# Layer 1's windowed attention: the sums of softmax weights move from VectorE to identity products on TensorE

## The chip, the cores and the metric

One Trainium2 chip, one of its cores. The metric is the device time of one execution in microseconds; shown are the median and the range of three executions, and one further execution was taken with the profiler.

## The reference, cut to what matters

The program is four layers, each an attention-like part and a feed-forward part, over 32 sequences of 256 rows with 128 channels, all in float32. The change touches the attention part of layer 1 only. There, every row t looks at a window of 32 keys (itself and the 31 rows before it), in 16 heads of 8 channels:

```python
delta = min(HORIZON, Tx)                          # 32
val_win = _windows(val, delta)
...
logits = bond_logits - damage * 10.0
logits = jnp.where(cmask[None, None], logits, -jnp.inf)
weights = jax.nn.softmax(logits, axis=-1)         # over the 32 keys
out = jnp.einsum('bntd,bntde->bnte', weights, val_win)
```

`bond_logits` and `damage` come out of two exact-gelu networks that are evaluated for each of the 32 offsets, with 16 hidden channels a head; they are the bulk of the work. What matters here is the denominator of the softmax: for each row and head, the sum of 32 exponentials.

## The kernel before, in words

`bond_attn_stage` runs layer 1's attention in 16 turns. A turn takes two sequences, that is four tiles of 128 rows (`T = 4`, 512 columns in transposed form). The hidden channels are taken in two halves of 8 heads, so a turn has 16 batches `b` of 4 offsets each (`BATCHES = 16`, half 0 is b = 0 to 7, half 1 is b = 8 to 15). For each batch

- VectorE adds shifted windows into `bond[b % 4]` (L1721) and `dmg[b % 4]` (L1725), 2048 elements a partition each;
- ScalarE applies gelu to both in place (L1990, L1994);
- TensorE multiplies them by small weights into `pBond` and `pDmg` (L1899), and after every fourth batch ScalarE copies a run out of PSUM (`copy_run`, L1982 and L1983).

The rest of a turn's attention is done one turn late, in places between the batches of the next turn, written out by hand as constants. In the list below, `last` is the previous turn. Each engine has its own program order and the engines meet through semaphores only.

- `logits` on TensorE at b = 0 and 1 turns the copied runs around into the four PSUM banks `p1` to `p4`.
- `softmax` on VectorE at b = 3 subtracts the highest logit of each row and head (L1662, L1664) and writes `weight`, laid out `[P, T, H, K]`: for one tile and head the 32 keys lie next to each other.
- `exps` on ScalarE after batch 3 takes the exponentials of `weight` in place (L1955).
- `totals` on VectorE at b = 4 (`TOTALS_AT`) waits for them, sums over the keys (a reduce over 2048 elements a partition into 64, L1672) and takes the reciprocal in place (L1674).
- `weigh_window` on VectorE at b = 5 to 12, one piece each (a tile has two pieces of 16 keys), multiplies a window of values, loaded by DMA, by the weights (L1682) into one of two buffers `prod`. It waits until TensorE has used the piece two before.
- `sum_window` on TensorE at b = 4 to 11, one piece each, adds up a piece's 16 keys in `p4` by 16 products with the identity (L1809).
- `scale_sums` on VectorE at b = 14 waits for all eight pieces and multiplies `p4` by `total` (L1691). After it come a transpose (L160), the output projection (L1825) and, at the next turn's b = 0 and 1, `result` (L1697) and the residual.

Between these stand the next turn's preparations: on TensorE `linear` of half 1 at b = 3, 4, 5 (L1875 to L1887), `rows` of the next turn at b = 6 (L160, L1836), `linear` of half 0 of the next turn at b = 8, 9, 10; on VectorE row statistics at b = 5 (L108), normalisation at b = 6 (L117), `difference` at b = 8 (L1706), `values` at b = 15 (L1712). On TensorE, within one b, the order is: the batch (L1899), `logits`, `linear` of half 1, `rows`, `sum_window`, `linear` of half 0, `values` and `transpose_out`, `project_out`. On VectorE it is: the two additions, `softmax`, `totals`, `weigh_window`, `scale_sums`, `result`, residual, statistics, normalisation, `difference`, `values`.

`p1`, `p2` and `p3` are the PSUM banks that `linear`, `rows`, `logits` and `project_out` share; `p3` has no writer between the last step of `linear` for half 1 (b = 5) and the first step of `linear` for the next turn's half 0 (b = 8). `Chain.link` makes an engine wait for the end of its own instruction. Turn 0 has no previous turn. After the last turn the same steps run for it once more with nothing beside them (the tail). `Fori` is the loop over turns 1 to 14 (2 to 14 on VectorE), its body written once.

Of the kernel before, what the change touches and what calls it, by code (L numbers as in the profile page):

```python
# [1472 lines left out]
def bond_attn_stage(nc, core, W):  # L1473
# [9 lines left out]
    T = 4  # L1483
# [10 lines left out]
    with ExitStack() as ctx:  # L1494
# [50 lines left out]
         bond_in, dmg_in, bond_act, dmg_act, bond_used, dmg_used, run_in_psum, run_copied, logits_in_psum, below_ready,  # L1545
         exp_ready, o_ready, oT_in_psum, oT_ready, y_in_psum, y_read) = (S.sem(s) for s in (
             "weights_in", "pad_ready", "setup_psum", "setup_ready", "pad_stored", "mean_in_psum", "diff_ready",
             "lin_in_psum", "lin_ready", "val_in_psum", "val_ready", "val_stored", "window_in0", "window_in1",
             "window_used", "prod_ready", "prod_used", "sums_in_psum", "bond_in", "dmg_in", "bond_act", "dmg_act",
             "bond_used", "dmg_used", "run_in_psum", "run_copied", "logits_in_psum", "below_ready", "exp_ready",  # L1550
             "o_ready", "oT_in_psum", "oT_ready", "y_in_psum", "y_read"))
        window_in = (window_in0, window_in1)
# [6 lines left out]
        SOFTMAX_AT = (3, 3)  # L1559
        EXP_AT, TOTALS_AT = 3, 4  # L1560
        LIN_1_AT = (3, 4, 5)
        WINDOWS_FROM = 5
        SUMS_FROM = 4
# [28 lines left out]
        with nc.Block() as block:  # L1592
# [46 lines left out]
            def _(eng):  # L1639
# [30 lines left out]
                def totals(i):  # L1670
                    eng.wait_ge(exp_ready, i + 1)
                    chain.link(eng.tensor_reduce(total[:, :].rearrange("p (t h) -> p t h", t=T),  # L1672
                                                 weight[:, :, :, :], AX.X, ALU.add))
                    chain.link(eng.reciprocal(total[:, :], total[:, :]))  # L1674

                def weigh_window(i, piece):

                    t, k = piece // 2, piece % 2
                    eng.wait_ge(window_in[k], i * (16 * T) + 16 * (t + 1))
                    eng.wait_ge(prod_used, i * PIECES + (piece + 1))  # L1680
                    wgt = weight[:, t, :, k * RUN:(k + 1) * RUN].rearrange("p h k -> p k h")
                    ins = eng.tensor_tensor(prod[k][:, :, :].rearrange("p k (h e) -> p k h e", h=H),  # L1682
                                            window[k][:, :, :].rearrange("p k (h e) -> p k h e", h=H),
                                            wgt.unsqueeze(3).to_broadcast([P, RUN, H, P // H]), ALU.mult)
                    ins.then_inc(prod_ready, 1)
                    eng.wait_ge(prod_ready, i * PIECES + (piece + 1))
                    eng.sem_inc(window_used, 1)
# [107 lines left out]
            def _(eng):  # L1795
# [8 lines left out]
                def sum_window(i, piece):  # L1804
# [7 lines left out]
                    if piece == PIECES - 1:  # L1812

                        eng.wait_ge(prod_used, i * PIECES + (PIECES + 2))
                        eng.sem_inc(sums_in_psum, 1)

                def transpose_out(i):

                    S.transpose_rows(eng, i, 0, p1, o, o_ready, oT_in_psum)
# [69 lines left out]
                def turn(i, last, more):  # L1889
                    for b in range(BATCHES):  # L1890
# [23 lines left out]
                        if more and b == ROWS_AT:  # L1914
                            rows(i + 1, i)
                        if last is not None:
                            piece = piece_at(b, SUMS_FROM)
                            if piece is not None:
                                sum_window(last, piece)
                        if more and b in LIN_0_AT:  # L1920
                            linear(i + 1, 0, LIN_0_AT.index(b))
                        if b == PROJECT_AT:

                            eng.wait_ge(lin_ready, i * (HALVES * LIN) + (HALVES + (1 if more else 0)) * LIN)
# [16 lines left out]
                logits(S.turns - 1, S.turns, range(T))  # L1941
                eng.wait_ge(below_ready, 2 * S.turns - 1)
                for piece in range(PIECES):
                    sum_window(S.turns - 1, piece)
# [1389 lines left out]
```

## Time and profile before

| | us |
|---|---|
| median of three runs (lowest, highest) | 9041.93 (9040.33, 9042.94) |
| the profiled execution, its own time | 9040.63 |
| its span in the profile | 9038.9 |
| PE (TensorE matmul) busy | 7822.3 |
| DVE (VectorE) busy | 6543.7 |
| ACT (ScalarE) busy | 5590.6 |
| POOL (GpSimd) busy | 1518.1 |

The page gives the busy time of each engine over the whole span, then groups of instructions by line. In timelines, every row is the start, the length, the engine, the line, the operation with its output and inputs and their shapes, and how many instructions are merged into the row; in brackets stands how long the engine had been idle before it and what released it. PE are matmuls, PEld the loads of their weights. A float32 product is two matmul instructions. A matmul's length contains the time until its last result, so lengths of matmuls in a series overlap and the distance between two starts is what each costs.

### The profile page before, as it was taken

To read this page: it belongs to the slowest core of one execution; us is meant where nothing else is said; L and a number is where in the kernel's file an instruction comes from. 1 tells how busy PE (TensorE), PEld (TensorE's weight loads), DVE (VectorE), ACT (ScalarE), POOL (GpSimd) and SP (SyncE) were. 2 spreads that over 40 slices of the span, in tenths; PEclk is the share of its full clock that TensorE was granted. 3 is DMA by queue.
4 is the path that set the end of the run, shared out by engine and by line. 5 is a ranking of instruction groups with operands and counts; after the bars stand their busy time and mean duration, and the time that the engine had idled before them with its cause. 6 is when DMAs were issued, how large, how long until landed. Compare 5 with 4: busy or idle time off the path is not lost. (4 is left out here: it accounts for less than half of the span.)

```text
span 9038.9 us, 153236 instructions
## 1 busy us (share of the span) xinstructions
PE 7822.3 (87%) x53946; PEld 5545.3 (61%) x53946; DVE 6543.7 (72%) x12980; ACT 5590.6 (62%) x9939; POOL 1518.1 (17%) x1289
## 2 busy tenths in 40 slices
PE   6788777999897888888879999588888888889998
PEld 5666666666674544444457776466665666666666
DVE  7999999677566999999943333777764666666776
ACT  5777777788445888888824443255552555527885
POOL 0000000000121000100001111244440433310002
PEclk8889889999999999999989999799999999999999
DMA  1000000000000222222210000000000000000000
GB/s 32 0 0 0 0 0 0 2 0 0 10 0 17 77 77 77 81 81 82 86 62 0 0 0 2 7 1 0 0 0 11 0 0 0 0 4 6 0 0 22
DMA packets 54916, 166.39 MB, mean 18 GB/s; under 512 B 8362, under 2 KB 32000, under 8 KB 38016
## 3 DMA queue, kind: packets, MB, share of 16 engines
q1 hardware_dynamic: 54784, 164.65, 5.2%
q8 instruction: 81, 1.33, 0.1%
q14 instruction: 51, 0.42, 0.0%
HBM read 156.21 MB, written 8.42 MB: 18 GB/s over the span
## 5 line engine op out<-in xcount | busy, mean ns | idle before, releaser
L1990 ACT ACTIVATE l1a_bond<-l1a_bond,l1a_pos 128x512 f32<-128x512 f32 x1024 | 655.8, 718 | 139.7 <-DVE l1a_bond L1721 138.8
L857 ACT ACTIVATE l1f_hT<-l1f_pH,l1f_b 128x512 f32<-128x512 f32 x512 | 351.8, 687 | 503.9 <-PE l1f_pH L776 495.5
L395 DVE TENSOR_TENSOR_SCAN l0a_state<-l0a_decay,l0a_drive 128x1024 f32<-128x1024 f32 x256 | 584.3, 2282 | 34.0 <-ACT l0a_decay L581 34.0
L1721 DVE TENSOR_TENSOR l1a_bond<-l1a_a_bond,l1a_b_bond_in 128x2048 f32<-128x2048 f32 x256 | 585.0, 2285 | 22.6 <-DVE l1a_prod L1682 12.5
L711 DVE SCALAR_TENSOR_TENSOR l1f_r<-l1f_pY,l1f_gates,l1f_r 128x128 f32<-128x128 f32 x512 | 144.2, 345 | 622.6 <-PE l1f_pY L784 622.6
L2497 POOL TENSOR_TENSOR l2t_inv<-l2t_n,minus_half 128x16 f32<-128x16 f32 x128 | 420.0, 3281 | 1041.5 <-DVE l2t_n L2402 1041.2
L1725 DVE TENSOR_TENSOR l1a_dmg<-l1a_a_dmg,l1a_b_dmg 128x2048 f32<-128x2048 f32 x256 | 585.0, 2285 | 0.0
L1809 PEld LDWEIGHTS l1a_p<-l1a_prod,ident 128*128 128x128 f32 x4096 | 471.6, 193 | 165.0 <-DVE l1a_prod L1682 130.3
L494 PE MATMUL l0a_pY<-l0a_prod,ident 128*128 128x256 f32 x2048 | 563.7, 425 | 1.1 <-DVE l0a_prod L400 1.1
L1809 PE MATMUL l1a_p<-l1a_prod,ident 128*128 128x128 f32 x4096 | 489.4, 278 | 74.4 <-DVE l1a_prod L1682 70.0
L575 ACT ACTIVATE l0a_dta<-l0a_dt,l0a_floor,l0a_a_neg 128x255 f32<-128x255 f32 x1024 | 528.4, 590 | 3.6 <-DVEq L352 3.6
L784 PEld LDWEIGHTS l1f_pY<-l1f_w,l1f_hT 128*128 128x128 f32 x4096 | 473.8, 192 | 39.6 <-issue 39.2
L1994 ACT ACTIVATE l1a_dmg<-l1a_dmg 128x2048 f32<-128x2048 f32 x256 | 487.4, 1904 | 0.0
L784 PE MATMUL l1f_pY<-l1f_w,l1f_hT 128*128 128x128 f32 x4096 | 479.1, 275 | 0.0
L494 PEld LDWEIGHTS l0a_pY<-l0a_prod,ident 128*128 128x128 f32 x2048 | 425.6, 219 | 64.7 <-DVE l0a_prod L400 1.5
L776 PE MATMUL l1f_pH<-l1f_xT,l1f_w 128*128 128x512 f32 x1024 | 461.9, 596 | 0.0
L2597 PE MATMUL l2t_pO<-l2t_v,l2t_probT 128*128 128x65 f32 (+1 forms) x3072 | 393.8, 273 | 1.7
L1391 ACT ACTIVATE l3a_prob<-l3a_pS,l3a_floor 128x128 f32<-128x128 f32 (+1 forms) x1024 | 347.5, 425 | 73.6 <-DVE l3a_floor L1100 73.0
L1391 ACT ACTIVATE l0t_prob<-l0t_pS,l0t_floor 128x128 f32<-128x128 f32 (+1 forms) x1024 | 346.5, 421 | 75.2 <-DVE l0t_floor L1100 74.8
L2597 PEld LDWEIGHTS l2t_pO<-l2t_v,l2t_probT 128*128 128x128 f32 (+1 forms) x3072 | 371.9, 190 | 23.3 <-issue 14.6
L1899 PE MATMUL l1a_pBond<-l1a_bond,l1a_w_bond 128*32 128x512 f32 x2048 | 287.6, 635 | 107.3 <-ACT l1a_bond L1990 101.5
L2400 DVE TENSOR_REDUCE l2t_n<-l2t_sq 128x16 f32<-128x1024 f32 x128 | 155.4, 1214 | 292.5 <-ACT l2t_sq L2696 292.5
(475 smaller groups left out, 19188.4 us busy)
## 6 DMA issues: line engine op xcount, KB each, us to landing
l1a_window<-val_rows SPq DMA_DIRECT2D x128, 1024.0 KB, 4.7
val_rows<-l1a_val SPq DMA_DIRECT2D x32, 128.0 KB, 1.9
out<-rows SPq DMA_DIRECT2D x1, 4096.0 KB, 15.9
l1f_w<-L_ffn_W SPq DMA_DIRECT2D x1, 2048.0 KB
l2t_wqkv<-L_ffn_wqkv SPq DMA_DIRECT2D x2, 768.0 KB, 4.5
l0a_w_conv<-L_attn_conv_w SPq DMA_DIRECT2D x1, 1024.0 KB, 4.9
l0a_pick<-bc_pick SPq DMA_DIRECT2D x1, 1024.0 KB, 6.9
l0f_w<-L_ffn_w SPq DMA_DIRECT2D x1, 1024.0 KB, 6.6
```

The lines of the kernel that those rows point to most:

```text
L395: chain.link(eng.tensor_tensor_scan(out=state[k][:, :, :].rearrange("p g s -> p (g s)"), data0=decay[k][:, :, :].rearrange("p g s -> p (g ...
L494: ins = eng.matmul(pY[:, half, :], core.ident[:, :], prod[w % 2][:, g, :], start=(s == 0), stop=(s == STATES - 1))
L575: ins = eng.activation(dta[k][:, g, 1:SEQ], dt[n][:, half, 1:SEQ], ACT.Relu, bias=floor[:, 0:1], scale=a_neg[:, half, first + g:first + g ...
L776: eng.matmul(pH[k % 4][:, :], w1[:, e, c * P:(c + 1) * P], S.xT[0][:, :], start=True, stop=True).then_inc(h_in_psum, 1)
L784: ins = eng.matmul(pY[e % 2][:, t * P:(t + 1) * P], hT[e % 2][:, c, t * P:(t + 1) * P], w2[:, e * FC + c, :], start=(c == 0), stop=(c == F ...
L1391: ins = eng.activation(prob[u % 2][:, r, lo:hi], pS[:, r, lo:hi], ACT.Exp, bias=floor[u % 2][:, a, r:r + 1], scale=scale)
L1721: eng.tensor_tensor(bond[b % RING][:, :, :, :], windows_of(a_bond, b), b_bond_in[:, half, :, :].unsqueeze(1).to_broadcast([P, BATCH, SEQS, ...
L1725: eng.tensor_tensor(dmg[b % RING][:, :, :, :], windows_of(a_dmg, b), b_dmg[:, half, :, :].unsqueeze(1).to_broadcast([P, BATCH, SEQS, SEQ]) ...
L1809: ins = eng.matmul(p4[:, t * P:(t + 1) * P], core.ident[:, :], prod[k][:, j, :], start=(k == 0 and j == 0), stop=(k == 1 and j == RUN - 1))
L1990: ins = eng.activation(bond[b % RING][:, j, :, :], bond[b % RING][:, j, :, :], ACT.Gelu, bias=pos[:, k:k + 1])
L1994: eng.activation(dmg[b % RING][:], dmg[b % RING][:], ACT.Gelu).then_inc(dmg_act, 1)
L2597: ins = eng.matmul(pO[:, g, hh * (D + 1):(hh + 1) * (D + 1)], probT[u % 2][lo:P, b, r * P:(r + 1) * P], v[n][lo:P, kb, 4 * g + hh, :], sta ...
```

## The change

The sum over keys is taken off VectorE. A new function `sum_weights` on TensorE adds the 32 keys by 32 products of the identity with `weight[:, :, :, k]`, a moving operand of 64 columns (tile and head) that lie 32 elements apart, accumulated in the first 64 columns of `p3`. It is placed at b = 6 (`WEIGHTS_AT`), behind `rows` and ahead of `sum_window`. `totals` on VectorE moves from b = 4 to b = 8, ahead of `weigh_window`; it waits for the new sums, takes the reciprocal of the PSUM columns straight into `total`, and then tells TensorE through `totals_read` that `p3` is free. TensorE waits for that ahead of `linear` of half 0 at b = 8 and ahead of b = 13. The wait for the exponentials on VectorE moves into `weigh_window`'s first piece. In the tail, `sum_weights` stands ahead of the eight `sum_window`.

```diff
-         EXP_AT, TOTALS_AT = 3, 4
+         EXP_AT, TOTALS_AT = 3, 8
          LIN_1_AT = (3, 4, 5)
+         WEIGHTS_AT = 6
...
                 def totals(i):
-                    eng.wait_ge(exp_ready, i + 1)
-                    chain.link(eng.tensor_reduce(total[:, :].rearrange("p (t h) -> p t h", t=T),
-                                                 weight[:, :, :, :], AX.X, ALU.add))
-                    chain.link(eng.reciprocal(total[:, :], total[:, :]))
+                    eng.wait_ge(totals_in_psum, i + 1)
+                    chain.link(eng.reciprocal(total[:, :], p3[:, 0:T * H]))
+                    eng.sem_inc(totals_read, 1)

                 def weigh_window(i, piece):
                     t, k = piece // 2, piece % 2
+                    if piece == 0:
+                        eng.wait_ge(exp_ready, i + 1)
...
+                def sum_weights(i):
+
+                    eng.wait_ge(exp_ready, i + 1)
+                    out = p3[:, 0:T * H].rearrange("p (t h) -> p t h", t=T)
+                    for k in range(K):
+                        ins = eng.matmul(out, core.ident[:, :], weight[:, :, :, k], start=(k == 0), stop=(k == K - 1))
+                    ins.then_inc(totals_in_psum, 1)
...
+                        if last is not None and b == WEIGHTS_AT:
+
+                            eng.wait_ge(lin_ready, i * (HALVES * LIN) + HALVES * LIN)
+                            sum_weights(last)
                         if last is not None:
                             piece = piece_at(b, SUMS_FROM)
                             if piece is not None:
                                 sum_window(last, piece)
                         if more and b in LIN_0_AT:
+                            if last is not None and b == LIN_0_AT[0]:
+                                eng.wait_ge(totals_read, last + 1)
                             linear(i + 1, 0, LIN_0_AT.index(b))
                         if b == PROJECT_AT:
+                            if last is not None:
+                                eng.wait_ge(totals_read, last + 1)
...
                 eng.wait_ge(below_ready, 2 * S.turns - 1)
+                sum_weights(S.turns - 1)
                 for piece in range(PIECES):
                     sum_window(S.turns - 1, piece)
```

## Rows read from the trace of the kernel before

**Rows 1.** The page, busy time of each engine.

```profile
PE 7822.3 (87%) x53946; PEld 5545.3 (61%) x53946; DVE 6543.7 (72%) x12980; ACT 5590.6 (62%) x9939; POOL 1518.1 (17%) x1289
```

**Rows 2.** The tile total: ns min/median/max, first and last start.

```profile
L1672 DVE TENSOR_REDUCE l1a_total<-l1a_weight x16: 2277/2279/2286, 2959.0 to 4564.1; 128x64 f32<-128x2048 f32 x16
```

**Rows 3.** Busy time by stretch: one turn, and its middle.

```profile
core 0: us, PE busy (x) PEld busy (x) DVE busy (x) ACT busy (x) POOL busy (x), PEclk, DMA share, GB/s
3608.98:3717.37 108.39, 90.96 (x642) 52.89 (x642) 104.68 (x83) 87.07 (x108) 10.17 (x4) 0.97 0.22 80
...
3636.00:3672.00 36.00, 33.56 (x247) 22.29 (x249) 34.83 (x17) 22.75 (x30) 0.00 (x0) 1.00 0.43 159
```

**Rows 4.** Timeline of VectorE in one turn, b = 3 to 14.

```profile
3603.98 0.69 DVE L1664 TENSOR_TENSOR l1a_weight<-l1a_p,l1a_highest 128x512 f32<-128x512 f32 x1
...
3608.98 2.28 DVE L1672 TENSOR_REDUCE l1a_total<-l1a_weight 128x64 f32<-128x2048 f32 x1
...
3611.30 0.55 DVE L1674 RECIPROCAL l1a_total<-l1a_total 128x64 f32<-128x64 f32 x1
...
3611.97 2.29 DVE L1721 TENSOR_TENSOR l1a_bond<-l1a_a_bond,l1a_b_bond_in 128x2048 f32<-128x2048 f32 x1
...
3616.39 2.28 DVE L1682 TENSOR_TENSOR l1a_prod<-l1a_window,l1a_weight 128x2048 f32<-128x2048 f32 x1
...
3639.49 2.29 DVE L1682 TENSOR_TENSOR l1a_prod<-l1a_window,l1a_weight 128x2048 f32<-128x2048 f32 x1
...
3679.15 0.68 DVE L1691 TENSOR_TENSOR l1a_r<-l1a_p,l1a_total 128x512 f32<-128x512 f32 x1
```

**Rows 5.** Timeline of TensorE in the same turn, b = 4 to 11.

```profile
3616.27 1.02 PE L1881 MATMUL l1a_p<-l1a_disp,l1a_w_small 128*128 128x512 f32 x2
...
3618.72 3.84 PE L1809 MATMUL l1a_p<-l1a_prod,ident 128*128 128x128 f32 x32 [1.44 <-DVE l1a_prod L1682]
...
3626.17 1.02 PE L1886 MATMUL l1a_p<-l1a_state,l1a_w_small 128*128 128x512 f32 x2
...
3627.03 1.02 PE L1887 MATMUL l1a_p<-l1a_disp,l1a_w_small 128*128 128x512 f32 x2
...
3627.89 3.73 PE L1809 MATMUL l1a_p<-l1a_prod,ident 128*128 128x128 f32 x32
...
3631.55 1.06 PE L1899 MATMUL l1a_pBond<-l1a_bond,l1a_w_bond 128*32 128x512 f32 x8
...
3633.41 0.66 PE L160 MATMUL l1a_p<-ident,l1a_xn 128*128 128x128 f32 x4
...
3635.63 3.73 PE L1809 MATMUL l1a_p<-l1a_prod,ident 128*128 128x128 f32 x32
...
3641.83 3.84 PE L1809 MATMUL l1a_p<-l1a_prod,ident 128*128 128x128 f32 x32 [0.62 <-DVE l1a_prod L1682]
...
3649.35 3.84 PE L1809 MATMUL l1a_p<-l1a_prod,ident 128*128 128x128 f32 x32 [1.83 <-DVE l1a_prod L1682]
...
3673.47 3.83 PE L1809 MATMUL l1a_p<-l1a_prod,ident 128*128 128x128 f32 x32 [0.31 <-PE l1a_pDmg L1899]
```

**Rows 6.** Timeline of ScalarE in the same turn, the exponentials.

```profile
3604.70 1.91 ACT L1955 ACTIVATE l1a_weight<-l1a_weight 128x2048 f32<-128x2048 f32 x1 [1.84 <-DVE l1a_weight L1664]
```

**Rows 7.** Timeline of TensorE in other stages: series with few columns.

```profile
4707.38 0.95 PE L791 MATMUL l1f_pL<-l1f_router,l1f_xT_route 128*128 128x8 f32 x8
4708.19 3.82 PE L784 MATMUL l1f_pY<-l1f_w,l1f_hT 128*128 128x128 f32 x32
...
6013.40 1.08 PE L2597 MATMUL l2t_pO<-l2t_v,l2t_probT 128*128 128x65 f32 x8
```

**Rows 8.** The tile prod: weight loads and matmuls of the window sums.

```profile
L1809 PEld LDWEIGHTS l1a_p<-l1a_prod,ident x4096: 186/192/333, 2968.6 to 4602.5; 128*128 128x128 f32 x196
L1809 PE MATMUL l1a_p<-l1a_prod,ident x4096: 272/275/551, 2968.6 to 4602.6; 128*128 128x128 f32 x196
```

**Rows 9.** Timeline of the stage's tail, VectorE and TensorE.

```profile
4564.12 2.29 DVE L1672 TENSOR_REDUCE l1a_total<-l1a_weight 128x64 f32<-128x2048 f32 x1 [1.98 <-ACT l1a_weight L1955]
...
4569.47 24.43 PE L1809 MATMUL l1a_p<-l1a_prod,ident 128*128 128x128 f32 x192 [8.77 <-DVE l1a_prod L1682]
```

More of the change, by code:

```diff
@@ L1545, in bond_attn_stage @@
          bond_in, dmg_in, bond_act, dmg_act, bond_used, dmg_used, run_in_psum, run_copied, logits_in_psum, below_ready,
-         exp_ready, o_ready, oT_in_psum, oT_ready, y_in_psum, y_read) = (S.sem(s) for s in (
+         exp_ready, totals_in_psum, totals_read, o_ready, oT_in_psum, oT_ready, y_in_psum, y_read) = (S.sem(s) for s in (
              "weights_in", "pad_ready", "setup_psum", "setup_ready", "pad_stored", "mean_in_psum", "diff_ready",
@@ L1550, in bond_attn_stage @@
              "bond_used", "dmg_used", "run_in_psum", "run_copied", "logits_in_psum", "below_ready", "exp_ready",
-             "o_ready", "oT_in_psum", "oT_ready", "y_in_psum", "y_read"))
+             "totals_in_psum", "totals_read", "o_ready", "oT_in_psum", "oT_ready", "y_in_psum", "y_read"))
         window_in = (window_in0, window_in1)
```

## The prediction

> **What bounds the kernel now.** I began with the page's busy shares [rows 1]: no engine is full over the whole program, so one stage has to be read by itself. The sums of softmax weights appear 16 times, between 2959 and 4564 us [rows 2]. Then busy time by stretch [rows 3]: in one turn of that stage (108.39 us, reduce to reduce) VectorE works 104.68 us, TensorE 90.96, ScalarE 87.07. VectorE is the bound, so its time is worth its full length if no wait replaces it. But from 3636 to 3672 us TensorE works 33.56 of 36 us: it has almost no room in the middle of the turn, just where the change puts work.
>
> Last I laid VectorE's order [rows 4] beside TensorE's [rows 5] in the turn between 3604 and 3680 us. The reader should see two lines that start from the same event, the end of the softmax subtractions at about 3604.7. VectorE runs nearly without gaps to product piece 3 at 3639.49. TensorE waits for ScalarE's copies, then from 3616.27 runs nearly without gaps: it waits only 1.44 us, for product piece 0, and starts the sum of piece 2 at 3635.63. All times below are on this turn's scale, and I give a difference as one of 15 turns that have a previous turn to finish; the 16th sum is in the tail.
>
> **VectorE, what goes.** The reduce at b=4 goes: start to start with the reciprocal 11.30 - 8.98 = 2.32 us [rows 4]. The reciprocal takes 11.97 - 11.30 = 0.67 us with its chain wait, is moved to b=8 and reads PSUM. No row has this form; VectorE's 512-element subtraction out of PSUM takes 0.69 us (1.35 ns an element), the 2048-element sum out of SBUF 2.28 us (1.11 ns) [rows 4], so 64 elements cost between 0 and 0.02 us more than now. I take 0. From bond batch 5 to the dmg batch 8, VectorE is therefore 2.99 us earlier, and reaches totals at 3639.49 - 2.99 = 3636.50. The new wait on the exponentials ahead of piece 0 costs nothing: they end at 3604.70 + 1.91 = 3606.61 [rows 6] and piece 0 would start at 3613.40.
>
> **TensorE, what comes.** Each sum is 32 products, in this kernel two matmul instructions each for f32 (32 products in two sums of windows are 64 records), so 64 instructions of 64 columns with the identity as weights. The form is not in the trace. Its two nearest neighbours are:
> - 65 columns, 128x128 weights: 8 instructions in 1.08 us [rows 7], (1.08 - 0.27) / 7 = 0.115 us start to start, 0.27 being the length of one (median 0.275 [rows 8]).
> - 128 columns with the identity: from 3627.89 to 3631.55 for 32, 0.1144 us [rows 5].
> Even 8 columns keep 0.81 / 8 = 0.101 us [rows 7]. Half the columns save nothing: the pitch is that of the weight loads, and in the sums of windows, where identity follows identity, there are 4096 loads for 4096 matmuls [rows 8]. None is skipped. I take 0.1144, so 64 take 7.32 us, and the last result is there at 63 x 0.1144 + 0.27 = 7.48 us after the first start. Bounds from rows: 0.101 gives 6.6 us. From below, columns alone: 512 columns go at 0.43 us an instruction (two in 0.86 us, L1886 to L1887 [rows 5]), so 64 columns at 0.054, a sum at 3.6 us. From above no row limits a read that steps 32 elements (the keys of one head are 32 apart); that is a rival below. I stay with 0.1144 because it is the row of the same weights in the same stage.
>
> **When it starts.** The sum of piece 0 no longer has to wait for the reduce: product 0 ends at 3618.67 - 2.99 = 3615.68, so it follows the last L1881 at about 3617.1 instead of 3618.72. From there to the sum of piece 2 TensorE had no gap (3635.63 - 3618.72 = 16.91 us, in which lie batches 5 and 6, the last linear step and the rows of the next turn). So the weight sums start at 3617.1 + 16.9 = 3634.0. TensorE's new waits ahead of them (exponentials, copies of layer half 1) are already met: the transposes just before wait for the same copies. ScalarE's queue after the exponentials is the same as before, and what it waits for from VectorE in between comes 3 us earlier, so nothing the change delays stands in front of this start.
>
> **The new wait.** The sums are there at 3634.0 + 7.5 = 3641.5. VectorE is at totals at 3636.5. It waits 5.0 us, with piece 3, the difference, and bond batch 9 queued behind it. Per turn: -2.32 + 5.0 = **+2.7 us**; piece 3 starts at 3641.5 + 0.67 = 3642.2 instead of 3639.49. In the stretch in which the change was to use idle TensorE there are only 2.4 us of idleness to take (36 - 33.56).
>
> **Whether a second wait follows.** TensorE then goes through the middle without any gap: sum of piece 2 from 3641.4, batch 7 at 3645.1 (a sum takes 3.66), piece 3 at 3647.0 (a batch takes 1.86, 3631.55 to 3633.41; its product ends at 3644.5); its own steps count: from the sum of piece 2 to that of piece 7 it took 3673.47 - 3635.63 = 37.84 us, of which 2.5 were waits for products (0.62 and 1.83) [rows 5], so the sum of piece 7 starts at 3641.4 + 35.3 = 3676.7 and ends 3.8 later at 3680.5, against 3677.3 before. Before, VectorE scaled the sums at 3679.15 [rows 4], a slack of 1.85 us; now 3679.15 + 2.7 = 3681.9 against 3680.5, slack 1.4. No second wait. The product buffers are freed in time too: product 4 starts at 3649.7, and its buffer is free at 3645.1. The waits on totals_read ahead of p3's next writers are met at about 3642, some 14 us before TensorE is at b=8's linear step. Past scaling, TensorE waits for ScalarE and VectorE again, nothing changes. ScalarE's copy of run 1 will wait for batch 7 to 3647, but the bonds of batch 9, next in its queue, come only at 3645.3 + 2.3 = 3647.6. No DMA is added; the window loads follow VectorE's pieces and shift with them.
>
> **Last turn and tail.** The last looped turn has no rows for a next one: TensorE loses 2.2 us of them ahead of the weight sums (3635.63 - 3633.41 [rows 5]), VectorE the statistics and the normalisation, about as much; I count it like the others. After the loops nothing overlaps: before, exponentials end at 4564.1, then come reduce, reciprocal and product 0: 4564.12 + 2.32 = 4566.44 for the reciprocal [rows 9]. Now it is at 4564.1 + 7.5 = 4571.6 at the earliest, 5.1 us later. TensorE starts slowly there: 192 matmuls took 24.43 us, where 192 x 0.1144 is 22.0 [rows 9]; I read the difference as a slower clock at their start. The weight sums would take that loss of 2.4 us upon themselves, and the sums of windows behind them lose it. Tail: +5 us.
>
> **Sum.** 15 x 2.7 + 5 = +45.5 us on the profiled execution's 9040.63 (span 9038.9); the median of the runs is 1.3 us above it, so 9041.93 + 45.5 = **9087**.
>
> **Where a rule of the skill speaks.** All moving operands in rows 5 and 7 (the 128x8, 128x65, 128x128 and 128x512 products) are read contiguously, at 0.43 us for 512 columns. The Trainium skill, page "Advanced Engine Details and Errata", section "Memory Cachelines", says that SBUF reads need at least two hits in one 16-byte line for full speed, and every element here lies in a line of its own. No run shows it for TensorE. If the penalty is up to twofold, 64 columns cost 2 x 0.054 = 0.108 us and hide under the load of 0.114: my sum stands.
>
> **Rivals.**
> - *Faster: the pitch is that of the columns*, since the same identity is used 64 times and its loads might be hidden. Weight sums take 3.6 us, are there at 3637.6, VectorE waits 1.1 us: -1.2 us a turn, -18; tail 4564.1 + 3.6 = 4567.7 against 4566.44, +1.2. About 9025. It decides where the pitch falls under (2.32 + 3636.5 - 3634.0) / 64 = 0.075 us; there the change breaks even. Against it: the 8-column row and one load for each matmul. 0.09 for it, 0.07 for a pitch between, about break-even, within 9041.93 -/+ 18.
> - *Much slower: the strided read bounds.* At four times the column's price, 0.215 us, the sums take 13.8 us, VectorE waits 11.4: +9.1 x 15 + 11 = +148, 9190. For it: nothing in the trace, only that one element in four of a line is used. VectorE's products read the same tensor with that step at 2.28 us for 2048 elements, as it reads contiguous rows [rows 4], but they use each weight eight times. By the Trainium skill's section named above the time would come out this way if its penalty passes twofold. 0.12.
> - *The forecast*, 0.72.
>
> **Numbers.** Within the forecast, the pitch from 0.101 to 0.115 is -0.9 to 0 us a turn: 9073 to 9088. I go down to 9055 for a pitch between the bounds (0.085 us gives 5.6 us a sum and +0.8 a turn) and up to 9135 for a part of the strided case (0.15 us gives 9.7 us a sum and +5 a turn, with 7 in the tail 9124). A difference of 0.2% (18 us) is about what a measurement here can tell from none. Faster 0.09, same 0.07, slower 0.84.
>
> **What would show it.** In the changed profile: 1024 matmuls of 128x64 in this stage with starts 0.114 us apart; no reduce into total; VectorE idle about 5 us ahead of the reciprocal, 15 times, released by the new matmuls; a turn of about 111.1 us; TensorE without gaps from batch 7 to piece 7; scaling with no wait. Wrong if the pitch is 0.06 (turn 107.2) or over 0.2 (turn over 117), or if VectorE's wait at scaling appears, which would mean that TensorE has become the bound of the middle.

## The result and the profile after

The changed kernel takes 9110.61 us (median of four, 9109.64 to 9110.78) against 9041.13 us before (9034.77 to 9042.94 over the four executions it was compared with): a ratio of 1.0078, with a 95% interval from 1.006 to 1.0095, +69.5 us. The forecast was +45.5 us, 9087, in a range from 9055 to 9135: slower, as forecast, and inside the range, but by half as much again.

The page of the kernel after, span and busy time (against [rows 1]):

```profile
span 9108.8 us, 155286 instructions
PE 7944.5 (87%) x54954; PEld 5674.5 (62%) x54970; DVE 6508.9 (71%) x12964; ACT 5590.4 (61%) x9939; POOL 1517.9 (17%) x1289
```

VectorE lost 35 us of work and TensorE gained 122. The loads and matmuls of the new products, from the view of the tile they write (ns min/median/max, first and last start):

```profile
L1824 PEld LDWEIGHTS l1a_p<-l1a_weight,ident x1024: 186/192/337, 2983.5 to 4636.6; 128*128 128x128 f32 x171
L1824 PE MATMUL l1a_p<-l1a_weight,ident x1024: 270/288/408, 2983.7 to 4636.8; 128*128 128x64 f32 x171
```

1024 matmuls of 64 columns and as many loads, as counted. Two turns by stretch, columns as in [rows 3]; a turn is now taken from reciprocal to reciprocal:

```profile
core 0: us, PE busy (x) PEld busy (x) DVE busy (x) ACT busy (x) POOL busy (x), PEclk, DMA share, GB/s
3213.31:3324.18 110.87, 96.45 (x707) 59.77 (x708) 102.66 (x82) 86.96 (x107) 10.17 (x4) 0.98 0.22 78
3775.23:3887.91 112.68, 99.53 (x707) 60.93 (x708) 102.65 (x82) 87.08 (x107) 10.17 (x4) 0.95 0.21 77
```

VectorE's work in a turn fell from 104.68 to 102.65 us, yet the turn grew from 108.39 to 110.87 and then 112.68 us. The first three turns between scalings take 110.9 to 111.5 us, the ten after them 112.6 to 112.9; only the length of the second kind was not foreseen, and it goes with a lower granted clock (0.95 against 0.98).

VectorE's timeline in the turn that begins at 3737.6 us (the end of the softmax), where [rows 4] had reduce, piece 3 and scaling:

```profile
3736.93 0.69 DVE L1665 TENSOR_TENSOR l1a_weight<-l1a_p,l1a_highest 128x512 f32<-128x512 f32 x1
...
3767.23 2.28 DVE L1727 TENSOR_TENSOR l1a_dmg<-l1a_a_dmg,l1a_b_dmg 128x2048 f32<-128x2048 f32 x1
3775.23 0.56 DVE L1673 RECIPROCAL l1a_total<-l1a_p 128x64 f32<-128x64 f32 x1 [5.71 <-PE l1a_p L1824]
3776.02 2.29 DVE L1684 TENSOR_TENSOR l1a_prod<-l1a_window,l1a_weight 128x2048 f32<-128x2048 f32 x1 [0.23 <-DVE l1a_total L1673]
...
3815.69 0.68 DVE L1693 TENSOR_TENSOR l1a_r<-l1a_p,l1a_total 128x512 f32<-128x512 f32 x1
...
3821.25 0.69 DVE L1714 TENSOR_TENSOR l1a_val<-l1a_p,l1a_b_val 128x512 f32<-128x512 f32 x1 [0.48 <-PE l1a_p L1853]
```

The softmax ends at 3736.93 + 0.69 = 3737.62 us. The forecast wait is there, 5.71 us for the new products; scaling waits for nothing; and there is a second wait, 0.48 us for `values`, that was not forecast. TensorE in the same turn (against [rows 5]), and below it the product for `values` and VectorE's use of it in the turn of [rows 5], before:

```profile
3737.75 2.07 PE L1885 MATMUL l1a_p<-l1a_xT,l1a_w_disp 128*128 128x512 f32 x2 [2.11 <-DVE l1a_weight L1665]
...
3749.36 1.91 PE L1891 MATMUL l1a_p<-l1a_disp,l1a_w_small 128*128 128x512 f32 x2
3751.07 3.78 PE L1811 MATMUL l1a_p<-l1a_prod,ident 128*128 128x128 f32 x32
...
3767.91 7.29 PE L1824 MATMUL l1a_p<-l1a_weight,ident 128*128 128x64 f32 x64
3775.02 3.77 PE L1811 MATMUL l1a_p<-l1a_prod,ident 128*128 128x128 f32 x32
...
3810.70 3.83 PE L1811 MATMUL l1a_p<-l1a_prod,ident 128*128 128x128 f32 x32 [0.31 <-PE l1a_pDmg L1909]
...
3819.95 1.16 PE L1853 MATMUL l1a_p<-l1a_w_val,l1a_xT 128*128 128x128 f32 x8
```

```profile
3682.72 1.16 PE L1843 MATMUL l1a_p<-l1a_w_val,l1a_xT 128*128 128x128 f32 x8
3684.15 0.68 DVE L1712 TENSOR_TENSOR l1a_val<-l1a_p,l1a_b_val 128x512 f32<-128x512 f32 x1
```

Measured from the end of the softmax (3603.98 + 0.69 = 3604.67 before [rows 4]), TensorE's product for `values` (b = 13) came at 3682.72 - 3604.67 = 78.05 us before and comes at 3819.95 - 3737.62 = 82.33 us now: 4.28 us later, which is what the turn grew (112.65 - 108.39 = 4.26). The 4.28 can be added up on TensorE: window sum 0 starts 0.60 earlier (14.05 to 13.45), the weight sums add 7.11 (3767.91 to 3775.02), from sum 0 to sum 2 it is otherwise 0.07 less, from sum 2 to sum 7 2.16 less (37.84 to 35.68, waits for products that are gone), from sum 7 to the `values` product 9.25 as before. TensorE had 2.8 us of idleness to give for 7.1 us of work. VectorE's own steps tell the same growth in two parts: scaling comes 3.59 us later after the softmax than before (78.07 against 3679.15 - 3604.67 = 74.48), in the main the wait ahead of the reciprocal less the reduce, and the other 0.67 us come behind scaling, most of them in the wait for `values`.

What lies between sum 2 and the `values` product besides TensorE is ScalarE; its timeline in the same turn:

```profile
3791.31 0.69 ACT L1985 ACTIVATE l1a_disp<-l1a_p,l1a_biases 128x512 f32<-128x512 f32 x1 [5.00 <-PE l1a_p L1885]
...
3808.57 0.69 ACT L1985 ACTIVATE l1a_b_bond_in<-l1a_p,l1a_biases 128x512 f32<-128x512 f32 x1 [1.12 <-PE l1a_p L1897]
...
3814.54 2.56 ACT L2009 ACTIVATE l1a_bond<-l1a_bond,l1a_pos 128x512 f32<-128x512 f32 x4
3816.99 1.91 ACT L2013 ACTIVATE l1a_dmg<-l1a_dmg 128x2048 f32<-128x2048 f32 x1
```

It waits 5.00 us for `linear` at b = 8 and 1.12 us for its last step (4.80 and 1.12 before), then has no gap up to the gelus of batch 13, which end at 3818.90; TensorE's batch 13 and then the `values` product follow at once.

The tail, TensorE and VectorE (against [rows 9]):

```profile
4624.08 13.08 PE L1824 MATMUL l1a_p<-l1a_weight,ident 128*128 128x64 f32 x64 [3.54 <-ACT l1a_weight L1974]
...
4640.36 31.26 PE L1811 MATMUL l1a_p<-l1a_prod,ident 128*128 128x128 f32 x256 [3.20 <-DVE l1a_prod L1684]
```

```profile
4637.20 0.56 DVE L1673 RECIPROCAL l1a_total<-l1a_p 128x64 f32<-128x64 f32 x1 [15.21 <-PE l1a_p L1824]
```

The weight sums take 13.08 us instead of 7.3, nearly all at half the clock (granted clock 0.54 from 4624.08 to 4636.00). From the end of the softmax to the scaling the tail takes 49.8 us (4622.0 to 4671.75) against 40.9 before (4562.15 to 4603.03): +8.9. The scalings account for the whole: the first comes 2.7 us later than before, the sixteenth 68.7 us later (4671.75 against 4603.03), 59.8 from 15 turns (4.0 each) and 8.9 from the tail.

### The profile page after: what moved, and what is told of

Its sections match the earlier page's. It is cut to its first block and busy times, and to the rows that moved or that the text cites. A ratio compares the mean times of both kernels' runs of the same rounds, so it can differ in the third digit from the quotient of the medians.

```text
span 9108.8 us, 155286 instructions
## 1 busy us (share of the span) xinstructions
PE 7944.5 (87%) x54954; PEld 5674.5 (62%) x54970; DVE 6508.9 (71%) x12964; ACT 5590.4 (61%) x9939; POOL 1517.9 (17%) x1289
## 5 line engine op out<-in xcount | busy, mean ns | idle before, releaser
L579 ACT ACTIVATE l0a_drive<-l0a_drive,l0a_tiny 128x1024 f32<-128x1024 f32 x256 | 292.4, 1142 | 118.0 <-DVE l0a_drive L359 118.0
```

## The experiments

**What the reduce is worth.** The kernel before without its sum.

```diff
-                    chain.link(eng.tensor_reduce(total[:, :].rearrange("p (t h) -> p t h", t=T),
-                                                 weight[:, :, :, :], AX.X, ALU.add))
-                    chain.link(eng.reciprocal(total[:, :], total[:, :]))
+                    chain.link(eng.reciprocal(total[:, :], core.minus_half[:, :]))
```

> The kernel before without its sum over the keys: the reduce is left out and the reciprocal is taken of a constant tile, so the softmax weights are not normalised. It prices what the change could at most win on VectorE. Theory A: the full 2.32 us a turn less the little that other waits take: turns of 106.1 us, tail 2.3 us less, 9041 - 37 = about 9004 us. Rival B2 (VectorE is not what sets the turn, TensorE's or ScalarE's chain takes over at once): turns of 107.5 us or more, over 9025 us.

Its weights are not normalised, so its result is another; only its time is of use. Measured: 9006.1 us, with 9043.5 for the kernel before beside it, -37.4 us; ratio 0.9959 (0.9945 to 0.9973). Turns take 106.06 to 106.2 us. VectorE did set the turn before the change, and the reduce was worth its 2.3 us a turn. The gain that the change was after is real; it was overpaid on TensorE.

**Moving the wait away.** One number.

```diff
-        EXP_AT, TOTALS_AT = 3, 8
+        EXP_AT, TOTALS_AT = 3, 9
```

> The changed kernel with one number changed: VectorE takes the reciprocal at b=9 instead of b=8. VectorE gets there some 7.6 us later on its own path, after the weight sums are done, so its wait of 3.9 to 5.8 us ahead of the reciprocal is gone. Theory A (TensorE's middle is full, so its 7.3 us are themselves on the path from the softmax to the scaling): the window sums still end at the same time, VectorE had only 1.2 us of slack at the scaling, so a wait of about 4.5 us for TensorE appears there; a turn goes from 112.65 to about 111.4 us, in all about 9092 us. Rival B (the misplaced wait ahead of piece 3 is the whole cost and TensorE has room): a turn falls by the whole wait, to about 107 us, in all about 9030 us.

Measured: 9105.6 us (9102.9 to 9110.1), ratio 1.0071 (1.0054 to 1.0088), and turns like those with the wait: 110.8 to 111.5 us in the first three, 112.62 to 112.90 in the ten after them. (Of the 5.0 us that it is shorter than the changed kernel, 3.0 are in the last turn, 106.66 against 109.70 us.) VectorE's timeline of a turn whose softmax ends at 3739.14 us:

```profile
3778.47 0.55 DVE L1673 RECIPROCAL l1a_total<-l1a_p 128x64 f32<-128x64 f32 x1
3780.35 2.29 DVE L1684 TENSOR_TENSOR l1a_prod<-l1a_window,l1a_weight 128x2048 f32<-128x2048 f32 x1 [1.32 <-PE l1a_p L1811]
...
3816.18 0.69 DVE L1693 TENSOR_TENSOR l1a_r<-l1a_p,l1a_total 128x512 f32<-128x512 f32 x1 [3.61 <-PEq L1817]
3822.78 0.69 DVE L1714 TENSOR_TENSOR l1a_val<-l1a_p,l1a_b_val 128x512 f32<-128x512 f32 x1 [1.50 <-PE l1a_p L1853]
```

The reciprocal waits for nothing. In its place stand a product buffer (1.32 us), the scaling (3.61) and the values (1.50). The scaling comes 1.0 us earlier after the softmax than in the changed kernel (77.04 against 78.07), but the values come at 83.64 against 83.63: the same. So rival B falls, and so does my 9092: the visible wait ahead of the reciprocal is not what sets the turn, since without it the turn is as long. The `values` product is, and with it TensorE's whole path from the softmax on.

**TensorE's work alone.** VectorE keeps its reduce; nobody uses the sums in PSUM.

```diff
-        EXP_AT, TOTALS_AT = 3, 8
+        EXP_AT, TOTALS_AT = 3, 4
...
-                    eng.wait_ge(totals_in_psum, i + 1)
-                    chain.link(eng.reciprocal(total[:, :], p3[:, 0:T * H]))
+                    eng.wait_ge(exp_ready, i + 1)
+                    chain.link(eng.tensor_reduce(total[:, :].rearrange("p (t h) -> p t h", t=T),
+                                                 weight[:, :, :, :], AX.X, ALU.add))
+                    chain.link(eng.reciprocal(total[:, :], total[:, :]))
```

> The changed kernel with VectorE's reduce and reciprocal back at b=4, as before; TensorE still makes the weight sums at b=6, but nobody waits for them (the sums are computed twice, the ones in PSUM are not used). Theory A: TensorE's window sums end about 76.9 us after the softmax, VectorE without the wait is at the scaling after 74.5, so VectorE waits 2.4 to 2.7 us there, plus 0.5 us for the values; a turn takes about 111.2 us and the tail loses some 8 us: about 9090 us. Rival B: TensorE has room, turns stay at 108.4 us, only the tail grows: about 9050 us.

Measured: 9122.0 us, ratio 1.0087 (1.007 to 1.0104), turns of 113.44 to 113.50 us but for the first, 115.09. The size was missed, by 32 us: scaling waits 3.2 us (3.6 in the first two turns) and not 2.4 to 2.7, the values 1.5 and not 0.5. The turn grew by 5.08 us over the one before, more than in the changed kernel: with the reduce back, window sum 0 waits for VectorE again, 2.32 us, and starts 14.17 us behind the softmax, so less of TensorE's idleness is taken up (7.11 less 2.16 is 4.95, and window sum 0 is 0.12 later than before). The work on TensorE costs this without any wait ahead of the reciprocal; the reduce taken away gave back 0.8 us a turn of it.

**Half the products.**

```diff
-                    out = p3[:, 0:T * H].rearrange("p (t h) -> p t h", t=T)
-                    for k in range(K):
-                        ins = eng.matmul(out, core.ident[:, :], weight[:, :, :, k], start=(k == 0), stop=(k == K - 1))
+                    out = p3[:, 0:2 * T * H].rearrange("p (a k) -> p a k", k=2)
+                    pairs = weight[:, :, :, :].rearrange("p t h k -> p (t h) k")
+                    for k in range(0, K, 2):
+                        ins = eng.matmul(out, core.ident[:, :], pairs[:, :, k:k + 2], start=(k == 0), stop=(k == K - 2))
```

`totals` adds the two partial sums of each head by a reduce of 128 elements (0.29 us) ahead of the reciprocal.

> The changed kernel with half the products: each takes two neighbouring keys of every head (128 columns), 16 products instead of 32, and VectorE adds the two partial sums of each head (128 elements into 64) ahead of the reciprocal. The pitch of an instruction is that of the weight load, so 32 instructions take 3.7 us instead of 7.3. Theory A: VectorE's wait falls from 5.7 to about 2.1 us, the small reduce adds 0.3: a turn takes about 109.3 us, the tail 5 to 6 us less: about 9055 us. If the columns set the pitch (twice as many of them), nothing changes: 9110 us.

Measured: 9047.3 us (9044.0 to 9058.1), ratio 1.001 (1.0 to 1.0019), turns of 109.2 us, wait 2.3 us. Three of the ten executions, the profiled one among them, lie at 9057 to 9058 us and seven at 9044 to 9050, so the turns of 109.2 us belong to the longer ones. In size it is as expected: half the instructions with twice the columns cost half, 0.112 us each (3751.61 to 3755.20 for 32) as with 64 columns. TensorE's 3.59 us less the same 2.8 of idleness would give 109.2 us. This does not tell what holds 64 columns at 0.111 us. A fixed price of an instruction with its load gives it, as in the rows of 8 and 65 contiguous columns (0.101 and 0.115 us). So would a stepped read at twice the column's price (0.108 us), since a pair has two neighbours on one line and 128 columns at 0.43 us for 512 are 0.108 us too. No run takes 64 columns from contiguous keys.

**Eights, contiguous and stepped.** 4 products of 512 columns. The two kernels differ in one line:

```diff
-                    groups = weight[:, :, :, :].rearrange("p t h (g k) -> p (t h) g k", g=4)
+                    groups = weight[:, :, :, :].rearrange("p t h (k g) -> p (t h) g k", g=4)
                     for g in range(4):
                         ins = eng.matmul(out, core.ident[:, :], groups[:, :, g, :], start=(g == 0), stop=(g == 3))
```

> The changed kernel with 4 products instead of 32: each takes eight neighbouring keys of every head (512 columns, 8 contiguous elements at a time), and VectorE adds the eight partial sums of each head (512 elements into 64) ahead of the reciprocal. By the 0.43 us that an instruction of 512 contiguous columns costs, the 8 instructions take 3.5 us, like the pairs. VectorE's reduce of 512 costs 0.7 us. A turn takes about 109.7 us, in all about 9055 us; the new wait is about 2.0 us.

> The same 4 products of 512 columns, but each takes every fourth key (keys g, g+4, g+8 ...), so that every element read lies 16 bytes from the next, on a line of its own. Theory S0 (a stepped read of the moving operand costs TensorE nothing): the same pitch of 0.43 us an instruction, the same turn as with contiguous eights. Theory S2 (up to twice as slow, which 64 columns behind a weight load would hide): 0.86 us an instruction, 6.9 us a sum, the wait ahead of the reciprocal grows by 3.4 us, a turn takes about 113 us.

TensorE's timeline, first contiguous, then stepped:

```profile
3844.04 3.60 PE L1827 MATMUL l1a_p<-l1a_weight,ident 128*128 128x512 f32 x8
3847.47 3.73 PE L1813 MATMUL l1a_p<-l1a_prod,ident 128*128 128x128 f32 x32
```

```profile
3769.80 7.36 PE L1827 MATMUL l1a_p<-l1a_weight,ident 128*128 128x512 f32 x8
3776.98 3.75 PE L1813 MATMUL l1a_p<-l1a_prod,ident 128*128 128x128 f32 x32
```

Eight instructions take 3.43 us contiguous (0.43 each) and 7.18 us stepped (0.90 each): S2. The stepped kernel takes 9103.1 us, ratio 1.0071 (1.0054 to 1.0087), with turns of 112.64 us, like the changed kernel, whose weight sums also take 7.1 us. The contiguous one takes 9053.4 us, ratio 1.0006 (0.9996 to 1.0016), but in two groups: four of its ten executions at 9028 to 9032 us, six at 9053 to 9057, nothing between. So the median near the expected 9055 says little. The profiled one is of the first group, with turns of 107.2 and 107.9 us in alternation, 2 us less than expected. In it window sum 0 starts 11.70 or 12.3 to 12.4 us behind the softmax, in the profile of the pairs 13.45 us. The granted clock over the whole execution is 0.946 or 0.947 in the four short ones and 0.944 or 0.945 in the six long ones.

**Holding the clock up.** In the changed kernel's late turns TensorE runs mostly at half the clock from the softmax until just before window sum 0. The two stretches from the softmax to sum 0 and from there to the reciprocal, in the changed kernel:

```profile
core 0: us, PE busy (x) PEld busy (x) DVE busy (x) ACT busy (x) POOL busy (x), PEclk, DMA share, GB/s
3737.50:3751.00 13.50, 10.14 (x24) 3.04 (x25) 13.19 (x15) 13.32 (x16) 0.73 (x1) 0.63 0.10 29
3751.00:3775.00 24.00, 24.00 (x181) 18.70 (x180) 17.98 (x12) 17.04 (x22) 4.35 (x2) 1.00 0.31 115
```

The low clock was there before the change too, but ended one product earlier. First the last two products ahead of window sum 0 before the change, then in an early turn of the changed kernel, whose wait ahead of the reciprocal is 3.92 us:

```profile
3614.54 1.89 PE L1880 MATMUL l1a_p<-l1a_disp_diff,l1a_w_small 128*128 128x512 f32 x2 [0.27 <-ACT l1a_disp_diff L1966]
3616.27 1.02 PE L1881 MATMUL l1a_p<-l1a_disp,l1a_w_small 128*128 128x512 f32 x2
```

```profile
3298.24 1.12 PE L1890 MATMUL l1a_p<-l1a_disp_diff,l1a_w_small 128*128 128x512 f32 x2 [0.60 <-ACT l1a_disp_diff L1985]
3299.20 1.02 PE L1891 MATMUL l1a_p<-l1a_disp,l1a_w_small 128*128 128x512 f32 x2
```

In the late turn above the same two take 2.07 and 1.91 us. Fillers into a PSUM bank that nobody reads at that time:

```diff
+                def fill(n):
+                    for _ in range(n):
+                        eng.matmul(pDmg[1][:, 0:P], core.ident[:, :], core.ident[:, :], start=True, stop=True)
...
                             if last is not None and b == LIN_1_AT[0]:
+                                fill(8)
                                 eng.wait_ge(below_ready, 2 * last + 2)
                             linear(i, 1, LIN_1_AT.index(b))
+                            if last is not None and b == LIN_1_AT[0]:
+                                fill(8)
```

> The changed kernel with two fillers on TensorE at b=3: 8 products of the identity with itself into an unused PSUM bank ahead of its wait for the softmax, and 8 more behind the first step of linear, both where it is idle for 2.1 to 2.2 us. Theory C (from turn 5 on the granted clock is at 1.2 GHz until TensorE is at the last product before window sum 0, which costs 1.9 us on the path from the softmax to the weight sums, and it is the idleness that brings the clock down): the clock stays up, VectorE's wait ahead of the reciprocal falls from 5.7 to about 4 us, turns from 112.65 to about 110.8 us, in all about 9085 us. Rival (the clock comes down anyway, or the fillers are in the way): turns stay at 112.6 us or grow, 9110 us or more.

Measured: 9111.3 us, ratio 1.0077 (1.006 to 1.0094), turns of 112.6 us: no gain. With 8 and 17 products (the second `fill(8)` made `fill(17)`):

> The kernel of the fillers with the second one 17 products long instead of 8: it covers all of TensorE's 3.8 us between the first step of linear and batch 4, where with 8 it was still idle for 2.0 us and the granted clock then came down for 6.8 us of the turn. Theory C (idleness brings the clock down, and the low clock at the last products of linear ahead of window sum 0 costs 1.9 us): now the clock stays at 2.4 GHz there, the wait ahead of the reciprocal falls to about 4 us, a turn to about 110.8 us, in all about 9085 us. Rival (the clock comes down through the matmuls of batch 4 and the short waits around them, whatever fills the long gap): 112.6 us a turn, 9110 us.

Measured: 9097.6 us (9093.6 to 9099.4), ratio 1.006 (1.0044 to 1.0075); the first four turns take 112.6 us, those from the fifth on 110.86 to 110.92. TensorE in a turn of the first filled kernel, then of the second; last, VectorE in the second:

```profile
3751.08 1.25 PE L1913 MATMUL l1a_pBond<-l1a_bond,l1a_w_bond 128*32 128x512 f32 x8 [1.98 <-ACT l1a_bond L2016]
3752.88 1.93 PE L1913 MATMUL l1a_pDmg<-l1a_dmg,l1a_w_damage_out 128*32 128x512 f32 x8 [0.56 <-ACT l1a_dmg L2020]
3755.09 2.08 PE L1894 MATMUL l1a_p<-l1a_disp_diff,l1a_w_small 128*128 128x512 f32 x2 [0.27 <-ACT l1a_disp_diff L1992]
3756.95 1.88 PE L1895 MATMUL l1a_p<-l1a_disp,l1a_w_small 128*128 128x512 f32 x2
```

```profile
3742.70 1.06 PE L1913 MATMUL l1a_pBond<-l1a_bond,l1a_w_bond 128*32 128x512 f32 x8
3744.51 1.07 PE L1913 MATMUL l1a_pDmg<-l1a_dmg,l1a_w_damage_out 128*32 128x512 f32 x8 [0.74 <-ACT l1a_dmg L2020]
3746.71 1.12 PE L1894 MATMUL l1a_p<-l1a_disp_diff,l1a_w_small 128*128 128x512 f32 x2 [1.14 <-ACT l1a_disp_diff L1992]
3747.67 1.02 PE L1895 MATMUL l1a_p<-l1a_disp,l1a_w_small 128*128 128x512 f32 x2
```

```profile
3772.65 0.56 DVE L1673 RECIPROCAL l1a_total<-l1a_p 128x64 f32<-128x64 f32 x1 [3.92 <-PE l1a_p L1824]
```

In the first kernel TensorE was idle for 1.98 us more behind the filler and then ran batch 4 and `linear` at half the clock (1.93, 2.08, 1.88 us). With that gap filled the same work runs at full clock (1.07, 1.12, 1.02), the wait ahead of the reciprocal is 3.92 us and the turn 110.9. Over the turns from 3200 to 4400 us the granted clock is 0.99 where the changed kernel has 0.96. So theory C holds for the turn, to a tenth of a microsecond; the total was missed by 12 us, of which the first four turns, which did not follow, make 7 (four times 1.7). Why those four did not is open, and so are the other 5 us.

**The tail as before.** After the last turn VectorE makes the sums by its own reduce; `sum_weights` goes from TensorE's tail.

```diff
-                totals(end)
+                totals_here(end)
...
-                sum_weights(S.turns - 1)
```

> The changed kernel with the tail as before: after the last turn VectorE makes the sums by its reduce, TensorE none. It prices the tail's share. The loops stay as they are (turns of 112.65 us). In the tail the weight sums ran 13.1 us at half the clock and put the reciprocal 12.8 us behind the exponentials instead of 2.3; some of it came back because the window sums then ran at a higher clock. Expected 9110.6 - 9 = about 9102 us. If the tail costs only what the weight sums cost at full clock (5 us): 9105 us.

Measured: 9100.2 us, ratio 1.0065 (1.0048 to 1.0082), 10.4 us less than the changed kernel. In its profile the tail takes 39.1 us from the end of the softmax to the scaling, against 49.8; its first three turns take 112.7 to 112.9 us, where the changed kernel's take 110.9 to 111.5, so the tail is worth 10.7 us by these two profiles and part of it went back in those turns. At the tail's scaling this profile is 6.6 us ahead of the changed kernel's, at the end 9.1; the other 2.5 us lie in later stages that the edit does not touch.

**Candidates.** Pairs and eights, each with the reciprocal at b = 9 and the tail as before, so that no wait ahead of the reciprocal is left.

> The candidate that may beat both kernels: products of pairs of keys (16 instead of 32), VectorE's small reduce and reciprocal at b=9, and the tail as before (VectorE's own reduce). Theory A: no wait ahead of the reciprocal (2.2 us a turn with pairs at b=8 goes); TensorE's window sums end about 73.3 us after the softmax, VectorE is at the scaling after 72.6, so a wait of about 0.7 us stays there; turns of about 107 us (109.2 before this step), the tail as in the kernel before: 9047 - 33 - 6 = about 9010 us. If TensorE's path is at its end with pairs too, a wait of 2 us or more shows at the scaling and turns stay near 109 us: about 9040 us.

> As the candidate with pairs, but with 4 products of eight contiguous keys and a reduce of 512 elements: TensorE 3.45 us instead of 3.7, VectorE 0.4 us more. Theory A: turns of 107.2 us and little wait, since VectorE's extra work stands where TensorE is on the path: about 9012 us, within 10 us of the pairs.

Measured: 9045.7 us (9042.7 to 9048.9), ratio 1.0005 (0.9996 to 1.0014), and 9042.5 us (9041.5 to 9046.2), ratio 1.0001 (0.9992 to 1.001). Both missed by over 30 us: the turns stay at 109.2 us, no shorter than for pairs at b = 8. VectorE's timeline with pairs:

```profile
3792.03 0.69 DVE L1701 TENSOR_TENSOR l1a_r<-l1a_p,l1a_total 128x512 f32<-128x512 f32 x1 [0.87 <-PEq L1825]
...
3798.62 0.69 DVE L1722 TENSOR_TENSOR l1a_val<-l1a_p,l1a_b_val 128x512 f32<-128x512 f32 x1 [1.50 <-PE l1a_p L1862]
```

The wait at the scaling is about what I expected (0.87 us), and again it is the values that decide, with 1.50 us. It is the finding of moving the wait once more: these expectations still took the scaling for the end of TensorE's path. In both profiles the clock is low as well: window sum 0 starts 13.45 us behind the softmax in nearly every turn, where it starts at 11.70 with the clock up. So their 109.2 us are TensorE's path with that loss in it.

Last, eights at b = 8 with both fillers and the tail as before:

> The last candidate: 4 products of eight contiguous keys and the small reduce at b=8, the two fillers (8 and 17 products) that kept the granted clock up, and the tail as before the change. The eights alone came out in two groups, near 9030 us (profiled: turns of 107.2 to 107.9 us, wait 0.7 us a turn) and near 9054 us. Theory C (the groups are the clock's doing, and the fillers hold it up): all executions fall in the fast group, turns of about 107.3 us, the tail some 5 us shorter: about 9023 us, below the kernel before. Rival (something else, such as TensorE's and ScalarE's chain, holds turns at 109.2 us as it did with the reciprocal at b=9): about 9048 us.

Measured: 9031.4 us (9024.1 to 9033.7) against 9039.7 before, ratio 0.999 (0.9981 to 0.9999). All eleven executions lie with the lower group; of the first 13 turns between scalings ten take 107.2 to 107.4 us and three 108.9. The three long ones are those in which window sum 0 starts 12.9 to 13.4 us behind the softmax and not 11.7. It is below both kernels, the one before by 8 us or 0.1%: that is less than the 18 us that I had called the limit of what can be told, so it is a small gain at best, though the interval ends just short of 1. It takes three steps (fewer, wider products; matmuls whose only use is to keep TensorE busy; the old tail), and leaves most of the 37 us that VectorE's reduce is worth.

## Why the prediction was right, and where not

- **VectorE was the bound and the reduce worth 2.32 us a turn: right.** Shown by the kernel without the sum, 2.33 us a turn.
- **An instruction of 64 columns costs what one of 65 or 128 costs: right.** (7.29 - 0.29) / 63 = 0.111 us against 0.1144 forecast. That the weight load sets it is argued and not shown: it rests on the rows of 8 and 65 columns, and the stepped read would give the same, as said at the pairs.
- **VectorE then waits for TensorE: right in kind.** 5.5 us in the first turn, 3.9 to 4.5 in the next three, 5.7 to 6.05 from the fifth on, against 5.0. The forecast put the start of the weight sums 29.3 us behind the softmax; it is 28.5 to 29.0 in the second to fourth turn and 30.3 in that of 3775. The term that was mis-sized is the time to window sum 0: I took it for the last L1881 as it stood before, where TensorE waited 1.44 us for a product right behind it, and did not see that a lower clock in that stretch, harmless under that wait, had now come onto the path. The fillers show it: without the low clock the wait is 3.92 us, as it is in two of the changed kernel's own early turns. Ten turns of 112.65 us instead of the 111.1 forecast make 15.5 of the 24 us by which the total was missed.
- **"No second wait": the step that failed.** I followed TensorE to the scaling (slack 1.4 us forecast) and wrote that nothing changes past it. The `values` product before had ended at 3683.88, VectorE took it up at 3684.15: 0.27 us, in the same turn, just behind the last row of [rows 4]. Of these 0.27 us VectorE's start needs 0.14 (now the product ends at 3821.11 and VectorE, which waits for it, starts at 3821.25). The product hangs on ScalarE's gelus of batch 13, those on ScalarE's copies of `linear` for half 0, and those on TensorE. So the turn grew by what TensorE's path grew, 4.26 us. On VectorE's side 3.59 of them lie ahead of scaling, where 2.7 were forecast, and 0.67 behind it, where nothing was. Moving the reciprocal shows that the path counts and not the one wait (the same turn without it), and so do both candidates at b = 9. The sign that I had named for TensorE as the bound, a wait at scaling, did not appear in the changed kernel, though TensorE's path had become the bound: the wait ahead of the reciprocal, on the same path, had already delayed VectorE by nearly as much.
- **15 turns of 2.7 us: 4.0 measured.** The three early turns (110.9 to 111.5 us) fit the 111.1 forecast, but partly by luck: in the turns of 110.9 us, whose clock is up again in time, scaling comes only 1.8 us later than before (76.27 against 74.48), and 0.7 us come behind it. The ten late ones at 112.65 do not fit.
- **Tail +5 us: +8.9 measured.** I let the weight sums take the 2.4 us of low clock that the window sums had had. They ran at half the clock nearly to their end, 5.6 us too long, and did not take it off the window sums: TensorE then waits 3.20 us, and the granted clock is 0.50 again over the first 4.6 us of those, as it was before the change. The window sums take 31.26 us for 256, where before 33.4 lay between first and last; of these 2.2 us, 1.6 were TensorE's wait for a product whose window VectorE had got late from DMA (3.99 us of wait), and that wait is gone.
- **Stepped reads: the cited rule holds, and the sum stood by a hair.** By 0.90 us for 512 columns, 64 stepped columns take 0.112 us, next to a measured pitch of 0.111. The step measured alone is 16 bytes, the changed kernel's is 128. The Trainium skill, page "Advanced Engine Details and Errata", section "Memory Cachelines", says that different lines for each element cost speed; the runs give the factor that the page does not, 2.1.
- The two rivals fell as they were priced: 0.111 us is neither the columns' 0.054 nor four times that. Of the second, a stepped read at twice the column's price may be true of the changed kernel, and it cost nothing beyond the pitch forecast.

## What to carry to other kernels

Work taken off the bound engine is only won where the engine that takes it over has idle time on its own path to every point where the first one picks results up; list all of these points with their slack, not only the nearest, since the smallest (here under 0.3 us at `values`, behind 2.8 us of idleness on TensorE's way there) decides. A wait that appears in the profile of the changed kernel is where the loss is paid, not always what causes it: move it in one run before building on it. And for sums over a short axis by identity products, take neighbouring elements and enough columns for each product: an instruction cost 0.10 to 0.115 us with 8 to 128 columns, so 32 products of 64 took 7.1 us, 16 of 128 took 3.59 and 4 of 512 took 3.43. Past 128 columns there was little left to gain, and the bound engine's own last sum grew from 0.29 to 0.69 us.

## What the runs showed that was not expected

- A moving operand of TensorE whose elements lie 16 bytes apart is read at half speed: 0.90 us against 0.43 for 512 float32 columns.
- In the ten turns from the fifth on the changed kernel pays 1.2 to 1.8 us more a turn than at first, with the same instructions, because TensorE's granted clock is at 1.2 GHz up to the last products ahead of window sum 0; with 8 discarded products in the gap before and 17 in a 3.8 us gap it stays at 2.4 GHz there and the turn is 110.9 us.
- A kernel can have two stable lengths by this: the eights alone ran at 9028 to 9032 or at 9053 to 9057 us, with the fillers at 9024 to 9034 only. No profile of the slower group was taken, but the granted clock of each execution parts the two (0.946 or 0.947 against 0.944 or 0.945), and in the last kernel's profile the turns of 108.9 us are those with the low clock ahead of window sum 0 (0.87 to 0.90 there, 1.00 in turns of 107.2).
